# The low part of k in the column scores: 48 rows instead of 96 in the second matmul

## The chip, the cores and the metric

The kernel runs on one core of a Trainium2 chip. The metric is the device time of one execution in microseconds (us), here the median of three runs. The engines are named as in the profile: PE is the matmul engine, PEld its weight loads, DVE, ACT and POOL the vector, scalar and general engines, and SP the engine whose queue (SPq) issues the DMAs.

## The reference

One transformer layer over 16 graphs of 512 nodes with 384 features, in float32, with 8 heads of 48 features. The adjacency matrix of a graph is added to the scores as a bias:

```python
q = split_heads(x @ wq + bq); k = split_heads(x @ wk + bk); v = split_heads(x @ wv + bv)
scores = jnp.einsum('bhqd,bhkd->bhqk', q, k) * scaling
scores = scores + attn_bias[:, None, :, :]
attn = jax.nn.softmax(scores, axis=-1)
ctx = jnp.einsum('bhij,bhjd->bhid', attn, v)
x = _rmsnorm(x + ctx_merged @ wo + bo, alpha1, gamma1)
x = _rmsnorm(x + jax.nn.silu(x @ w1 + b1) @ w2 + b2, alpha2, gamma2)
```

(`ctx_merged` stands for the heads put side by side again.) Around it stands one more residual sum with the layer's input and a layer norm.

## The kernel before

The program has two phases, one after the other: attention for all 16 graphs (`attention_phase`) and the feed-forward part for all 16 (`feed_forward_phase`). Every engine has its own list of instructions, written out by hand in an order that interleaves heads and graphs; engines wait for each other through semaphores. A "batch" is one graph.

Matmuls take operands of type float32r, which hold fewer bits than float32. So an operand is split in two, a high part (the rounded value) and a low part (the rest), and a product is the sum of high times high, high times low and low times high.

For the scores of a head the split is stacked along the rows of the operands (the contraction). `q_rows` holds in rows 0 to 47 the high part of q and in rows 48 to 95 the low part. `k1_rows` holds the high part of k twice, in rows 0 to 47 and 48 to 95. So one matmul over 96 rows gives (q high + q low) times k high. `k2_rows` holds in rows 0 to 47 the low part of k.

Scores are computed twice for each head:

- Row scores (`row_scores`, line 1176): queries on the output's partitions, 96 rows of `q_rows` and `k1_rows`, into the PSUM tile `ps_r`. DVE adds the adjacency tile and takes the negated maximum of each query (`row_maximum`, line 966). SP copies the maxima of a head by a DMA into row 96 of `q_rows` (`relay_maximum`, line 488).
- Column scores (`column_scores`, lines 1186 and 1188): keys on the output's partitions, so that the exponentials can be used as an operand of the next product. For each of the four blocks of 128 keys two matmuls accumulate into one bank of PSUM, `ps_c`. The first takes 97 rows: the 96 rows of `k1_rows` and `q_rows`, and row 96, where `k1_rows` holds ones and `q_rows` the negated maxima. The second adds k low times q high. It takes 96 rows of `k2_rows` and `q_rows`; rows 48 to 95 of `k2_rows` are zeros, so the low part of q that meets them adds nothing. Before the first block of a head PE waits for the relayed maxima (line 1182).

DVE then adds the transposed adjacency tile (line 978), ACT takes the exponential (801) and rounds it to its high part (808), POOL forms the low part (663), and PE multiplies both with the values (`attend`, line 1203). PE also runs the projections of q, k and v of this and the next batch (line 1150). The order of PE's list is that of its `batch` function: pairs of column scores, single row scores, pairs of `attend` and projections of nine matmuls alternate. Between the projection `k1` (line 1309) and the end of a batch's list stand seven pairs of column scores, `(6, 1)` to `(7, 3)`.

The zeros of `k2_rows` are written once, at the start, by a memset on POOL (line 745). All rows of `k2_rows` that hold data are filled by DMAs that SP issues: for the first two heads of the first batch by `stack_first` (line 463), later by `load_rows` (line 482). Before the first `stack_first` SP waits until two memsets have counted up the semaphore `rows_set` (line 625): the one of the ones in `k1_rows` on DVE (line 1095) and the one of the zeros on POOL. POOL itself waits on the same semaphore after its memset (line 746), and then on the DMA of wk (line 750) to split wk (lines 751 and 753).

Matmul operands on PE must sit on the partitions of the rows that they multiply: the 97 rows, the 96 rows and the 128 rows of the other matmuls all start at partition 0.

Of the kernel before, what the change touches and what calls it, by code (L numbers as in the profile page):

```python
# [17 lines left out]
FP32 = mybir.dt.float32  # L18
# [7 lines left out]
DH = D // H  # L26
# [11 lines left out]
PAIR = 2 * DH  # L38
# [66 lines left out]
def wait_past(eng, sem, value):  # L105

    if isinstance(value, int) and value <= 0:
        return
    eng.wait_ge(sem, value)
# [200 lines left out]
def attention_phase(nc, shared, x, xT, adj, adjT, wq, bqT, wk, bkT, wv, bvT, wo, bo, w1, b1T, alpha1, gamma1,  # L310
                    ctx_dram, qk_dram):
    ctx = ExitStack()
    with ctx:  # L313
        def sb(name, shape, dt=FP32):
            return ctx.enter_context(nc.sbuf_tensor(name, shape, dt))

        def pb(name, shape):
            return ctx.enter_context(nc.psum_tensor(name, shape, FP32))

        def sem(name):  # L320
            return ctx.enter_context(nc.semaphore(name))
# [11 lines left out]
        q_rows = sb("q_rows", [P, H, N], FP32R)  # L333
# [3 lines left out]
        k2_rows = sb("k2_rows", [P, H, N], FP32R)  # L337
# [13 lines left out]
        ps_c = [pb(f"ps_c{i}", [P, N]) for i in range(TT)]  # L351
# [11 lines left out]
        rows_set = sem("rows_set")  # L363
# [17 lines left out]
        columns_ready = sem("column_scores_ready")  # L381
# [30 lines left out]
        def score_no(b, h, t):  # L412
            return H * TT * b + TT * h + t + 1
# [25 lines left out]
        def _(sp):  # L439
# [51 lines left out]
            def load_w1(i):  # L491
                raw, src, _, _ = w1_part(i)
                sp.dma_start(raw, src).then_inc(w1_loaded[i], DMA)
# [128 lines left out]
            for t in range(TT):  # L622
                load_adj(0, t)

            sp.wait_ge(rows_set, 2)
            for h in GROUPS[0]:
                stack_first("k", h)
                stack_first("q", h)
# [22 lines left out]
        def _(pool):  # L651
# [14 lines left out]
            def split_w1(i):  # L666
                raw, _, hi, lo = w1_part(i)
                shared.split_w1(pool, raw, hi, lo, w1_loaded[i], W1_ORDER.index(i))
# [73 lines left out]
            pool.affine_select(out=ident[:, :], in_=ident[:, :], compare_op=ALU.not_equal, fill=1.0,  # L742
                               base=0, pattern=[[-1, P]], channel_multiplier=1).then_inc(consts_ready, 1)
            pool.wait_ge(consts_ready, 4)
            pool.memset(k2_rows[0:PAIR, :, :].bitcast(FP32), 0.0).then_inc(rows_set, 1)
            pool.wait_ge(rows_set, 2)
            wk_raw = probs[:, :, :, :].rearrange("p a t n -> p (a t n)")[:, 0:KT * D]\
                .rearrange("p (k n) -> p k n", k=KT)
            wk_hi, wk_lo = w_hi["k"][:, :, REST_COLS], w_lo["k"][:, :, REST_COLS]
# [379 lines left out]
        def _(pe):  # L1129
# [49 lines left out]
            def column_scores(b, h, *kts):  # L1179
                for kt in kts:  # L1180
                    if kt == 0:
                        pe.wait_ge(max_relayed[h % 2], DMA * (H // 2 * b + h // 2 + 1))

                    wait_past(pe, logits_ready, score_no(b, h, kt) - TT)
                    toks = slice(kt * P, (kt + 1) * P)
                    nc.tensor.matmul(ps_c[kt][:, :], lhsT=k1_rows[0:MAX_ROW + 1, h, toks],  # L1186
                                     rhs=q_rows[0:MAX_ROW + 1, h, :], start=True, stop=False)
                    nc.tensor.matmul(ps_c[kt][:, :], lhsT=k2_rows[0:PAIR, h, toks],  # L1188
                                     rhs=q_rows[0:PAIR, h, :], start=False, stop=True).then_inc(columns_ready, 1)

            def attend(b, h, *kts):
                out = ps_g[shared_bank(f"pv{h}")][0:V_COLS, :]
# [28 lines left out]
            def batch(b, first=False, last=False):  # L1221
# [4 lines left out]
                def projection(step):  # L1226
# [13 lines left out]
                    elif last:  # L1240

                        pe.wait_ge(shared.resid1_ready, TT)

                column_scores(b, 0, 0, 1, 2, 3)
                row_scores(b, 2, 0, 1)
                projection("k2")
                if not first:
                    attend(b - 1, 7, 0, 1, 2)
                row_scores(b, 2, 2, 3)
                column_scores(b, 1, 0)  # L1250
                if not first:
                    attend(b - 1, 7, 3)
# [4 lines left out]
                if not first:  # L1257
                    value(1)
                column_scores(b, 1, 1, 2)
                row_scores(b, 3, 2)  # L1260
                if not first:
# [616 lines left out]
```

## Time and profile before

| | us |
|---|---|
| median of 3 runs | 2007.66 (2001.81 to 2012.01) |
| the profiled execution | 2008.74, its span 2007.0 |
| PE busy | 1892.8 (94%) |
| DVE busy | 1356.4 (68%) |
| POOL busy | 1334.9 (67%) |
| ACT busy | 1123.1 (56%) |
| mean granted PE clock | 0.967 of full speed |

The span is the time from the first to the last instruction of the profiled execution; 1.74 us lie around it. Busy shares are averages over two phases with different limits. The granted clock is the share of full speed (2.4 GHz) that the chip allowed PE; its two levels are 1.2 and 2.4 GHz. A matmul's record has a start and a modelled end: successive matmuls overlap in the records, so the distance between two starts tells what one costs in a stream, and the recorded duration is longer than that.

### The profile page before, as it was taken

What the parts mean: (1) busy time and instruction counts of PE and PEld (TensorE: products, weight loads), DVE (VectorE), ACT (ScalarE), POOL (GpSimd) and SP (SyncE); (2) the same over time, 40 slices, a digit from 0 to 9 for tenths busy, and PEclk for the clock granted to TensorE, in tenths of its full rate; (3) what the DMA queues carried; (4) which work ended last, traced back from release to release, by engine and by line L of the source; (5) the groups of instructions that cost most, each with busy time, mean ns of one, the idle gap of its engine ahead of it and who ended that gap; (6) DMA issues with size and microseconds to landing.
All of it is one profiled execution on the core that took longest, in us unless ns stands there. A gap on an engine that the chain in (4) does not pass through costs nothing. (4 is left out here: it accounts for less than half of the span.)

```text
span 2007.0 us, 35573 instructions
## 1 busy us (share of the span) xinstructions
PE 1892.8 (94%) x8800; PEld 1639.8 (82%) x8800; DVE 1356.4 (68%) x2584; ACT 1123.1 (56%) x2101; POOL 1334.9 (67%) x1310
## 2 busy tenths in 40 slices
PE   5899999999999999999887899999999999999998
PEld 4677778777787777877665899999999999999997
DVE  4777768777787777877666665656665656566645
ACT  1777777776777767777556344344433443444433
POOL 1876677776777657767768776666676766666743
PEclk8999999999999999999888999999999999999999
DMA  6667865678655776577724222222211222222011
GB/s 206 176 171 199 230 179 163 177 193 231 191 158 163 199 218 184 169 197 211 205 64 142 75 79 83 84 84 84 83 53 42 77 80 84 84 84 84 16 40 40
DMA packets 167511, 264.89 MB, mean 132 GB/s; under 512 B 31024, under 2 KB 60208, under 8 KB 167472
## 3 DMA queue, kind: packets, MB, share of 16 engines
q1 hardware_dynamic: 167472, 264.44, 45.0%
q8 instruction: 16, 0.26, 0.0%
q14 instruction: 23, 0.19, 0.0%
HBM read 170.86 MB, written 92.27 MB: 131 GB/s over the span
## 5 line engine op out<-in xcount | busy, mean ns | idle before, releaser
L663 POOL TENSOR_TENSOR p_lo<-probs,p_hi 128x512 fp32r<-128x512 f32 x512 | 649.7, 1297 | 307.4 <-ACT p_hi L808 265.9
L966 DVE CUSTOM_DVE_ANT_0 row_logits<-ps_r,adj_s 128x512 f32<-128x512 f32 x512 | 352.5, 688 | 202.1 <-PE ps_r L1176 156.3
L801 ACT ACTIVATE probs<-probs 128x512 f32<-128x512 f32 x512 | 306.3, 623 | 138.2 <-DVE probs L978 138.0
L978 DVE TENSOR_TENSOR probs<-ps_c,adjT_s 128x512 f32<-128x512 f32 x512 | 340.5, 684 | 36.7 <-issue 17.8
L808 ACT ACTIVATE p_hi<-probs 128x512 fp32r<-128x512 f32 x512 | 307.3, 622 | 2.1
L1709 DVE TENSOR_TENSOR h_lo<-hidden,h_hi 128x512 fp32r<-128x512 f32 x192 | 174.3, 910 | 169.2 <-ACT h_hi L1613 169.1
L1186 PE MATMUL ps_c<-q_rows,k_rows 97*128 97x512 f32 x512 | 217.0, 424 | 55.0 <-DMA q_rows<-neg_max 54.7
L1820 PE MATMUL ps_y<-w_hi,h_hi 128*128 128x384 f32 x768 | 257.9, 336 | 0.0
L1820 PE MATMUL ps_y<-w_hi,h_lo 128*128 128x384 f32 x768 | 256.8, 334 | 0.0
L1820 PE MATMUL ps_y<-w_lo,h_hi 128*128 128x384 f32 x768 | 256.8, 334 | 0.0
L1203 PE MATMUL ps_g<-p_hi,v_s 128*112 128x512 f32 x512 | 210.2, 410 | 19.9 <-POOL p_lo L663 18.8
L1774 PE MATMUL ps_h<-in_hi,weights_hi 128*128 128x512 f32 x576 | 225.8, 392 | 0.5 <-PEq L313 0.5
L1774 PE MATMUL ps_h<-in_hi,weights_lo 128*128 128x512 f32 x576 | 225.2, 391 | 0.0
L1774 PE MATMUL ps_h<-in_lo,weights_hi 128*128 128x512 f32 x576 | 224.3, 389 | 0.0
L1188 PE MATMUL ps_c<-q_rows,k_rows 96*128 96x512 f32 x512 | 214.7, 419 | 0.0
L1176 PE MATMUL ps_r<-k_rows,q_rows 96*128 96x512 f32 x512 | 203.8, 429 | 10.6 <-DMA q_rows<-weights_lo 6.7
L1605 ACT ACTIVATE hidden<-ps_h,b_c 128x512 f32<-128x512 f32 x192 | 131.9, 687 | 145.7 <-PE ps_h L1774 145.5
L1203 PE MATMUL ps_g<-p_lo,v_s 128*112 128x512 f32 x512 | 208.1, 406 | 0.0
L1591 ACT ACTIVATE squares<-y 128x384 bf16<-128x384 f32 x64 | 33.5, 524 | 290.9 <-DVE y L1656 290.9
L1176 PEld LDWEIGHTS ps_r<-k_rows,q_rows 96*128 96x128 f32 x512 | 154.2, 311 | 41.6 <-DVE neg_max L966 13.9
L1186 PEld LDWEIGHTS ps_c<-q_rows,k_rows 97*128 97x128 f32 x512 | 102.4, 200 | 87.6 <-issue 36.1
L1820 PEld LDWEIGHTS ps_y<-w_lo,h_hi 128*128 128x128 f32 x768 | 144.2, 188 | 0.0
(118 smaller groups left out, 3825.5 us busy)
## 6 DMA issues: line engine op xcount, KB each, us to landing
ctx_dram<-ctx_stage SPq DMA_DIRECT2D x128, 224.0 KB, 3.0
k_rows<-qk_dram SPq DMA_DIRECT2D x96, 288.0 KB, 6.0
ctx_raw<-ctx_dram SPq DMA_DIRECT2D x15, 1792.0 KB, 7.8
qk_dram<-weights_hi SPq DMA_DIRECT2D x47, 512.0 KB, 2.8
qk_dram<-weights_lo SPq DMA_DIRECT2D x47, 512.0 KB, 3.8
q_rows<-qk_dram SPq DMA_DIRECT2D x64, 288.0 KB, 4.4
adj_s<-in_adj SPq DMA_DIRECT2D x64, 256.0 KB, 5.6
adjT_s<-in_adjT SPq DMA_DIRECT2D x64, 256.0 KB, 4.7
```

What stands on the lines that cost most here:

```text
L663: pool.tensor_tensor(p_lo[:, h % 2, kt, :], probs[:, h % 2, kt, :], p_hi[:, h % 2, kt, :].bitcast(FP32), ALU.subtract).then_inc(p_lo_done, 1)
L801: nc.scalar.activation(probs[:, h % 2, kt, :], probs[:, h % 2, kt, :], ACT.Exp).then_inc(exp_done, 1)
L808: nc.scalar.activation(p_hi[:, h % 2, kt, :], probs[:, h % 2, kt, :], ACT.Copy).then_inc(p_hi_done, 1)
L966: nc.vector.tensor_tensor_reduce(out=row_logits[:, :], in0=ps_r[qt % 2][:, :], in1=adj_s[:, qt, :], scale=-1.0, scalar=BIG, op0=ALU.add, o ...
L978: nc.vector.tensor_tensor(probs[:, h % 2, kt, :], ps_c[kt][:, :], adjT_s[:, kt, :], ALU.add).then_inc(logits_ready, 1)
L1176: nc.tensor.matmul(ps_r[qt % 2][:, :], lhsT=q_rows[0:PAIR, h, qt:N:TT], rhs=k1_rows[0:PAIR, h, :], start=True, stop=True).then_inc(rows_re ...
L1186: nc.tensor.matmul(ps_c[kt][:, :], lhsT=k1_rows[0:MAX_ROW + 1, h, toks], rhs=q_rows[0:MAX_ROW + 1, h, :], start=True, stop=False)
L1188: nc.tensor.matmul(ps_c[kt][:, :], lhsT=k2_rows[0:PAIR, h, toks], rhs=q_rows[0:PAIR, h, :], start=False, stop=True).then_inc(columns_ready, 1)
L1203: last = nc.tensor.matmul(out, lhsT=v_s[:, kt, h, :], rhs=p[:, h % 2, kt, :], start=(kt == 0 and part == 0), stop=(kt == TT - 1 and part = ...
L1709: nc.vector.tensor_tensor(h_lo[:, j, :], hidden[:, j % BUFS, :], h_hi[:, j, :].bitcast(FP32), ALU.subtract).then_inc(h_lo_done, 1)
L1774: last = nc.tensor.matmul(out_ps, lhsT=lhsT, rhs=rhs, start=(n == 0), stop=(n == 3 * len(pairs) - 1))
L1820: end = nc.tensor.matmul(ps_y[t % 2][:, 0:D], lhsT=lhsT, rhs=rhs, start=(n == 0), stop=(n == 3 * JT - 1))
```

## The change

The second matmul of the column scores takes rows 0 to 47 of `k2_rows` and `q_rows` instead of rows 0 to 95 (`DH` is 48, `PAIR` is 96). The memset of zeros on POOL and POOL's wait behind it go, and SP waits for one memset instead of two.

```diff
-            sp.wait_ge(rows_set, 2)
+            sp.wait_ge(rows_set, 1)
...
-            pool.memset(k2_rows[0:PAIR, :, :].bitcast(FP32), 0.0).then_inc(rows_set, 1)
-            pool.wait_ge(rows_set, 2)
...
-                    nc.tensor.matmul(ps_c[kt][:, :], lhsT=k2_rows[0:PAIR, h, toks],
-                                     rhs=q_rows[0:PAIR, h, :], start=False, stop=True).then_inc(columns_ready, 1)
+                    nc.tensor.matmul(ps_c[kt][:, :], lhsT=k2_rows[0:DH, h, toks],
+                                     rhs=q_rows[0:DH, h, :], start=False, stop=True).then_inc(columns_ready, 1)
```

## Rows read from the trace of the kernel before

**Rows 1.** The page's first two parts: busy time by engine, and 40 slices.
```profile
span 2007.0 us, 35573 instructions
PE 1892.8 (94%) x8800; PEld 1639.8 (82%) x8800; DVE 1356.4 (68%) x2584; ACT 1123.1 (56%) x2101; POOL 1334.9 (67%) x1310
...
PE   5899999999999999999887899999999999999998
PEld 4677778777787777877665899999999999999997
DVE  4777768777787777877666665656665656566645
ACT  1777777776777767777556344344433443444433
POOL 1876677776777657767768776666676766666743
PEclk8999999999999999999888999999999999999999
```

**Rows 2.** Windows: stretch, length, busy us by engine (instructions), clock, DMA share, GB/s.
```profile
100.00:1000.00 900.00, 845.95 (x3548) 694.98 (x3548) 674.88 (x1509) 647.51 (x1206) 637.97 (x506) 0.96 0.68 190
...
1081.00:2007.00 926.00, 911.33 (x4752) 840.46 (x4752) 570.86 (x857) 384.19 (x727) 591.44 (x712) 1.00 0.21 72
```

**Rows 3.** Waits of PE from 100 to 1000 us: total us, times, longest.
```profile
PE ps_c L1186 <- DMA q_rows<-neg_max: 47.1, 27, 3.6
PE ps_g L1203 <- POOL p_lo L663: 6.1, 2, 3.7
PE ps_r L1176 <- DVE neg_max L966: 0.3, 1, 0.3
```

**Rows 4.** Groups by line and form: busy us, mean ns | idle us before, releasers.
```profile
L1774 PE MATMUL ps_h<-in_hi,weights_hi 128*128 128x512 f32 x576 | 225.8, 392 | 0.5 <-PEq L313 0.5
L1186 PE MATMUL ps_c<-q_rows,k_rows 97*128 97x512 f32 x512 | 217.0, 424 | 55.0 <-DMA q_rows<-neg_max 54.7 <-DVE probs L978 0.3
L1188 PE MATMUL ps_c<-q_rows,k_rows 96*128 96x512 f32 x512 | 214.7, 419 | 0.0
...
L1774 PEld LDWEIGHTS ps_h<-in_lo,weights_hi 128*128 128x128 f32 x576 | 108.4, 188 | 20.6
L1188 PEld LDWEIGHTS ps_c<-q_rows,k_rows 96*128 96x128 f32 x512 | 103.8, 203 | 21.0
L1186 PEld LDWEIGHTS ps_c<-q_rows,k_rows 97*128 97x128 f32 x512 | 102.4, 200 | 87.6 <-issue 36.1 <-DMA q_rows<-neg_max 30.6 <-DVE probs L978 0.9
L1203 PEld LDWEIGHTS ps_g<-p_lo,v_s 128*112 128x112 f32 x512 | 93.5, 183 | 28.8
```

**Rows 5.** Timeline of PE within a batch: start us, us, instruction, idle before.
```profile
469.18 0.50 PE L1186 MATMUL ps_c<-q_rows,k_rows 97*128 97x512 f32 x1 [0.64 <-DMA q_rows<-neg_max]
469.51 0.40 PE L1188 MATMUL ps_c<-q_rows,k_rows 96*128 96x512 f32 x1
469.75 0.63 PE L1176 MATMUL ps_r<-k_rows,q_rows 96*128 96x512 f32 x2
...
470.68 0.40 PE L1186 MATMUL ps_c<-q_rows,k_rows 97*128 97x512 f32 x1
470.91 0.39 PE L1188 MATMUL ps_c<-q_rows,k_rows 96*128 96x512 f32 x1
471.14 0.40 PE L1203 MATMUL ps_g<-p_hi,v_s 128*112 128x512 f32 x1
```

**Rows 6.** Timeline of PE at the start of the next batch.
```profile
478.90 0.62 PE L1176 MATMUL ps_r<-k_rows,q_rows 96*128 96x512 f32 x1
...
481.88 0.50 PE L1186 MATMUL ps_c<-q_rows,k_rows 97*128 97x512 f32 x1 [2.37 <-DMA q_rows<-neg_max]
482.21 0.43 PE L1188 MATMUL ps_c<-q_rows,k_rows 96*128 96x512 f32 x1
482.45 0.62 PE L1186 MATMUL ps_c<-q_rows,k_rows 97*128 97x512 f32 x1
482.87 0.63 PE L1188 MATMUL ps_c<-q_rows,k_rows 96*128 96x512 f32 x1
```

**Rows 7.** Timelines of SP and DVE ahead of that start.
```profile
469.43 0.33 SPq L447 DMA_DIRECT2D adj_s<-in_adj  x1
...
476.06 0.69 DVE L966 CUSTOM_DVE_ANT_0 row_logits<-ps_r,adj_s 128x512 f32<-128x512 f32 x1 [1.52 <-DMA adj_s<-in_adj]
...
476.84 0.48 SPq L488 DMA_DIRECT2D q_rows<-neg_max  x1
```

**Rows 8.** Timeline of the first 18 us, POOL and SP.
```profile
2.04 3.51 POOL L745 MEMSET k_rows<- 96x4096 f32 x1
...
5.72 2.89 SPq L447 DMA_DIRECT2D adj_s<-in_adj  x4
...
11.85 1.70 POOL L751 CAST weights_hi<-probs 128x768 fp32r<-128x768 f32 x1 [6.31 <-DMA probs<-in_wk]
...
13.61 1.90 SPq L463 DMA_DIRECT2D k_rows<-weights_hi  x3
```

## The prediction

> **What bounds the kernel now.** I read the page's slices first. PE is at nine tenths or more in nearly all of the 40, in both phases, while DVE, ACT and POOL never stay there [rows 1]. A busy PE in the records is not PE at its peak, because the records overlap; so next I looked at the distance between starts. In the middle of an attention batch the starts of three matmuls of 512 columns lie at 470.68, 470.91 and 471.14: 0.23 us each, although each record lasts 0.39 to 0.40 us [rows 5]. PE takes the next matmul about 0.16 us ahead of the recorded end of the last one, and the weight load of about 0.2 us [rows 4] costs nothing beside it. Attention is therefore a stream on PE, in which a matmul costs its distance between starts. Third, the waits: from 100 to 1000 us PE waits 47.1 us for the relayed maxima, in 27 places, and hardly for anything else [rows 3]. Fourth, the windows: over the same 900 us the granted clock averages 0.96; in the feed-forward phase it is 1.00 [rows 2]. What a change in attention adds to PE's stream lands in the time, apart from what these waits take up. The feed-forward phase is not touched.
>
> **The change part by part.**
>
> The count of matmuls stays at 512 pairs [rows 4] (16 batches, 8 heads, 4 key blocks), and each still streams 512 columns past 128 columns of weights.
>
> Fewer rows alone are worth nothing: weight loads of 97 rows take 200 ns, of 96 rows 203 ns, of 128 rows 188 ns (this one at the full clock throughout), and only the one with 112 instead of 128 columns is a little shorter, 183 ns [rows 4]. Nor do the matmuls go by rows: 128 rows by 512 columns take 392 ns at the full clock, 96 rows 0.39 to 0.40 us [rows 4, 5]. I take 0 us for it.
>
> The memset of zeros goes, 3.51 us of POOL from 2.04 us on. POOL then waits anyway until 11.85 us for wk's DMA; SP, which waits for the zeros, issues adjacency loads from 5.72 to 8.61 us and its first stack load only at 13.61 us, when the projected k is there [rows 8]. The cover is 8 us in SP's case, so the gain is 0 us. No DMA is added or moved. What is queued behind the waits that go loses nothing.
>
> What may cost something is the place of the 48 rows in the array. Every matmul of this trace has 96, 97 or 128 rows [rows 4]; none has fewer, so none shows what PE does between a matmul that needs the whole height of the array and one that half of its 128 rows would hold. I suppose that PE empties its pipeline at each such border. Each of the 512 low matmuls stands between two tall ones (97 rows before, 97, 96 or 128 behind), so there are 1024 borders. Price of one, from rows:
>
> - The tail. The next matmul may then not start ahead of the end of the last: 0.39 instead of 0.23 us, 0.16 us [rows 5].
> - The weight load. It isn't prefetched beside the last matmul either. The row nearest to it is a matmul that starts on an empty PE: behind the wait that ends at 469.18 the next start comes at 469.51, 0.33 us later instead of 0.23; 0.10 us more [rows 5].
>
> Together 0.26 us, times 1024: 266 us. The lower bound of a border is 0 (no emptying; a border can't speed up its neighbours, but see the second rival for a gain further on). The upper is the tail and the whole of a weight load, 0.16 + 0.19 = 0.35 us [rows 4, 5], 358 us in all. I take 0.26 because an emptied PE is what the row at 469.18 shows; both ends stay in the range.
>
> The rule behind this supposition is in the Trainium skill, "TensorEngine Tiling (Array Packing)", Key Properties: a change of tiling mode, not merely of tile, drains the TensorE; its Performance Considerations give a contraction of up to 64 rows to 2x row tiling. No run so far shows either. By it, the change costs the sum above; if no mode were changed it would cost nothing.
>
> What takes up part of it. At the start of a batch PE waits, here 2.37 us, for the maxima [rows 6]. The wait goes back to transfers: the last adjacency tile was issued at 469.43, DVE could use it only at 476.06, the relay was issued at 476.84, and PE went on at 481.88 [rows 6, 7]. While these transfers run, PE's list holds seven pairs of column scores behind the projection k1, whose stored result SP's loads follow. Seven pairs at 2 x 0.26 us more are 3.6 us, more than 2.37. So PE arrives later and these waits should nearly go: up to 47 us [rows 3]. With them goes the slow clock behind them. After 2.37 us of idling the matmuls from 482.45 on lie 0.42 us apart, the 1.2 GHz level; after 0.64 us of it they keep 0.23 to 0.24 [rows 5, 6], so emptying for 0.26 us should not lower the clock. A mean of 0.96 from levels 1 and 0.5 is 8% of 900 us, 72 us, at the lower level; the same work at the upper one takes 36 us less [rows 2]. Together 83 us come back.
>
> Net: 266 - 83 = 183 us. The profiled execution took 2008.74 us (span 2007.0 [rows 1] and 1.74 around it), so 2192 us; from the median of the runs, 2007.66, which is 1.1 us less, 2191. I give 2190.
>
> **The rivals.**
>
> The border is cheaper. If the weight load is still prefetched and only the tail is paid, the gross is 164 us and the net some 81 us: 2090. If only the load is exposed, 0.10 x 1024 = 102 us gross, 19 us net, 2027. For it: a modelled end says little of when the array is really empty. Against it: nothing, the trace doesn't show a border.
>
> Faster: the border costs less than what it gives back. It is one mechanism, at the start of each batch: a small delay of PE fills the wait for the maxima, which was lost time, and the clock stays up, as it did behind the 0.64 us wait [rows 5]. At 47 us of borders (0.046 us each) the waits are just filled and the 36 us of clock remain as a gain: 1972. It decides at 83 / 1024 = 0.081 us a border; below that the change wins. For it: the waits are there and the clock falls behind them [rows 6]. Against: half of the tail alone is already 0.08 us, and the waits shorten only as far as transfers don't move along with PE.
>
> No change: PE doesn't treat 48 rows differently, as it doesn't 97 and 96 and 128 [rows 4], and the memset was hidden: 2008, give or take the spread of the three runs. The Trainium skill, "TensorE: Matmul & The Clock Gate", Why this matters for your kernels, says that a single matmul of 32 rows takes the same time as one of 128; taken alone that rule gives 2008 as well. Here the low matmul is never alone but alternates with tall ones, and no row shows such an alternation.
>
> Slower still: no wait is given back for its clock (the emptying keeps the activity of PE low, and the clock stays at 0.96 or less) and a whole weight load is exposed: 358 - 47 = 311 us, 2319.
>
> **How the numbers follow.** Full borders, 2090 to 2310 around 2190: 0.55, and above that 0.03. Cheap borders, 2030 to 2090: 0.25. No change: 0.10. Faster by the returned waits: 0.07. The range from 2030 to 2310 leaves out 0.07 + 0.10 + 0.03 = 0.20. Faster by over 0.5% 0.07, within 0.5% 0.10, slower by over 0.5% 0.83; 0.5%, 10 us, is about what a measurement of this kernel can tell from no change, the three runs being 10 us apart.
>
> **What would show it.** In the changed kernel's timeline, the distance from line 1186's start to 1188's, and from 1188's to the next: 0.49 us each in the full case, 0.39 with the tail alone, 0.33 with the load alone, 0.23 with no border. The weight load of 1188 would start at the end of 1186's matmul instead of beside it. The waits for the maxima over 100 to 1000 us (that stretch reaches fewer batches then) should fall far below 47 us and the granted clock rise towards 1.00. The feed-forward phase should keep its length, 926 us at clock 1.00 [rows 2], and the first stack load on SP its place at 13.6 us. The prediction is wrong if the starts keep 0.23 us, if the waits for the maxima stay as they are although the borders cost their 0.26 us, or if the clock drops in the column scores.

## The result, and the profile after

The changed kernel takes 2212.21 us (median of 4 runs), the kernel before 2006.56: a ratio of 1.1027, interval 1.0984 to 1.1071. The forecast was 2190, from 2030 to 2310. In the profiled executions the span grew from 2007.0 to 2217.1 us, by 210.1 us.

The whole difference lies in attention. The feed-forward phase now starts at 1291 us and is as long as before, 926 us [rows 2]; the window from 1295 us below leaves out its first matmuls. Windows of the changed kernel (columns as in [rows 2]):

```profile
100.00:1000.00 900.00, 885.47 (x2961) 582.93 (x2961) 569.71 (x1255) 549.90 (x1006) 526.69 (x417) 0.93 0.56 157
100.00:1200.00 1100.00, 1078.01 (x3593) 707.66 (x3592) 694.66 (x1527) 669.05 (x1223) 650.32 (x516) 0.92 0.57 159
1295.00:2217.00 922.00, 907.55 (x4736) 837.29 (x4734) 568.95 (x853) 381.04 (x723) 590.46 (x709) 0.99 0.21 71
```

In 900 us of attention PE now runs 2961 matmuls where it ran 3548 [rows 2], though it counts as busy for longer. The granted clock did not rise with fewer waits, it fell, from 0.96 to 0.93.

The timeline of PE shows why (start, duration, instruction; the lines have moved up by two, so 1184 is the matmul with 97 rows and 1186 the one with 48):

```profile
488.49 0.40 PE L1201 MATMUL ps_g<-p_lo,v_s 128*112 128x512 f32 x1
488.72 0.39 PE L1184 MATMUL ps_c<-q_rows,k_rows 97*128 97x512 f32 x1
489.04 0.49 PE L1186 MATMUL ps_c<-q_rows,k_rows 48*128 48x512 f32 x1
489.46 0.48 PE L1201 MATMUL ps_g<-p_hi,v_s 128*112 128x512 f32 x1
489.78 0.39 PE L1201 MATMUL ps_g<-p_lo,v_s 128*112 128x512 f32 x1
490.01 0.40 PE L1201 MATMUL ps_g<-p_hi,v_s 128*112 128x512 f32 x1
```

Starts that lay 0.23 us apart [rows 5] lie 0.32 (97 rows to 48), 0.42 (48 to the next) and 0.32 apart; then the stream is back at 0.23. That is 0.37 us more for one low matmul with its two borders. The weight loads of the same stretch tell the parts (PEld; idle before, and what ended it):

```profile
488.49 0.19 PEld L1184 LDWEIGHTS ps_c<-q_rows,k_rows 97*128 97x128 f32 x1
489.04 0.18 PEld L1186 LDWEIGHTS ps_c<-q_rows,k_rows 48*128 48x128 f32 x1 [0.36 <-issue]
489.46 0.17 PEld L1201 LDWEIGHTS ps_g<-p_hi,v_s 128*112 128x112 f32 x1 [0.24 <-POOL p_lo L663]
489.56 0.18 PEld L1201 LDWEIGHTS ps_g<-p_lo,v_s 128*112 128x112 f32 x1
```

The load of 97 rows starts at 488.49, with the matmul ahead of it, and is hidden. The load of 48 rows starts only at 489.04, with its own matmul, and so does the load behind it, at 489.46. So at each border a tail of 0.09 us passes first (0.32 instead of 0.23), and then the load, about 0.10 us of which is exposed (0.42 instead of 0.32, and the 0.32 behind the border).

Some waits of PE shrank. Over the whole span the wait for the maxima went from 54.7 us [rows 4] to 24.4, and all waits of PE together from 106 to 65:

```profile
PE ps_c L1184 <- DMA q_rows<-neg_max: 24.4, 10, 7.0
PE ps_g L1201 <- POOL p_lo L663: 11.8, 7, 4.3
```

The clock is the surprise. Head 2's call covers four key blocks, eight matmuls with a border at each. Before it PE streams without a gap:

```profile
297.05 0.34 PE L1148 MATMUL ps_g<-weights_hi,in_lo 128*128 128x384 f32 x1
297.22 0.39 PE L1184 MATMUL ps_c<-q_rows,k_rows 97*128 97x512 f32 x1
297.54 0.49 PE L1186 MATMUL ps_c<-q_rows,k_rows 48*128 48x512 f32 x1
...
299.69 0.50 PE L1184 MATMUL ps_c<-q_rows,k_rows 97*128 97x512 f32 x1
300.11 0.59 PE L1186 MATMUL ps_c<-q_rows,k_rows 48*128 48x512 f32 x1
300.64 0.81 PE L1174 MATMUL ps_r<-k_rows,q_rows 96*128 96x512 f32 x1
301.25 0.63 PE L1201 MATMUL ps_g<-p_hi,v_s 128*112 128x512 f32 x1
```

At the end of the call the records lengthen, and windows over these stretches give the granted clock, 1.00 and then 0.57:

```profile
296.00:300.00 4.00, 4.00 (x15) 2.34 (x13) 3.13 (x8) 2.63 (x7) 2.86 (x3) 1.00 0.08 9
300.00:304.00 4.00, 4.00 (x10) 2.52 (x9) 2.58 (x6) 1.92 (x4) 3.49 (x3) 0.57 0.00 0
```

No wait stands ahead of this drop; in the kernel before, the one shown stood behind a wait [rows 6]. The clock's record in the two traces says the same of the others. Between 100 and 1000 us the kernel before has 16 drops to the lower level, each at a wait of 1.6 us or more. The changed kernel has 22; 8 of them are at waits, and 14 have no wait near and stand behind three or four pairs of column scores in a row.

### The profile page after: what moved, and what is told of

It reads as the page before. It is cut to its first block and busy times, and to the rows that moved or that the text cites. A ratio compares the mean times of both kernels' runs of the same rounds, so it can differ in the third digit from the quotient of the medians.

```text
span 2217.1 us, 35572 instructions
## 1 busy us (share of the span) xinstructions
PE 2144.7 (97%) x8800; PEld 1648.8 (74%) x8800; DVE 1369.0 (62%) x2584; ACT 1135.5 (51%) x2101; POOL 1334.5 (60%) x1309
## 5 line engine op out<-in xcount | busy, mean ns | idle before, releaser
L1186 PE MATMUL ps_c<-q_rows,k_rows 48*128 48x512 f32 x512 | 271.0, 529 | 0.0
L1184 PE MATMUL ps_c<-q_rows,k_rows 97*128 97x512 f32 x512 | 239.4, 468 | 24.4 <-DMA q_rows<-neg_max 24.4
L1174 PE MATMUL ps_r<-k_rows,q_rows 96*128 96x512 f32 x512 | 241.1, 504 | 8.1 <-DMA q_rows<-weights_lo 6.6
L1201 PE MATMUL ps_g<-p_hi,v_s 128*112 128x512 f32 x512 | 232.4, 454 | 11.8 <-POOL p_lo L663 11.8
L1186 PEld LDWEIGHTS ps_c<-q_rows,k_rows 48*128 48x128 f32 x512 | 99.0, 193 | 169.6 <-issue 169.6
L1201 PE MATMUL ps_g<-p_lo,v_s 128*112 128x512 f32 x512 | 217.7, 425 | 0.0
```

Of the source, the lines that this page charges most:

```text
L1174: nc.tensor.matmul(ps_r[qt % 2][:, :], lhsT=q_rows[0:PAIR, h, qt:N:TT], rhs=k1_rows[0:PAIR, h, :], start=True, stop=True).then_inc(rows_re ...
L1186: nc.tensor.matmul(ps_c[kt][:, :], lhsT=k2_rows[0:DH, h, toks], rhs=q_rows[0:DH, h, :], start=False, stop=True).then_inc(columns_ready, 1)
L1201: last = nc.tensor.matmul(out, lhsT=v_s[:, kt, h, :], rhs=p[:, h % 2, kt, :], start=(kt == 0 and part == 0), stop=(kt == TT - 1 and part = ...
```

## The experiments

**Does the height of the array decide, or the number of rows?** Two kernels differ from the one before in one number. The rows kept beside the 48 of data are some of its zeros, and memset and waits stay.

```diff
-lhsT=k2_rows[0:PAIR, h, toks], rhs=q_rows[0:PAIR, h, :]
+lhsT=k2_rows[0:64, h, toks], rhs=q_rows[0:64, h, :]     # the other kernel: 0:65
```

> The kernel before, its low matmul with 64 rows (48 of data, 16 of zeros); memset and waits kept. Theory 'border' (a matmul that fits into half of the array's 128 rows makes PE empty itself before and after, about 0.18 us each in the trace of after, and crowded borders lower the clock): 64 rows still fit, so as after, 2212 us, within 10, low matmuls 0.42 to 0.43 us apart from their neighbours. Rival 'rows' (the cost grows with each row left out): 32 of 48 rows left out, 2006 + 2/3 of 206 = 2143 us. If the memset mattered, the time would differ from after by more than the runs' spread.

> The kernel before, its low matmul with 65 rows. 'Border': 65 rows don't fit into half of the array, no border, 2006 us within 10, starts 0.23 us apart, clock 0.967. 'Rows': 31 of 48 rows left out, 2006 + 31/48 of 206 = 2139 us.

With 64 rows: 2211.63 us, 1.1028 (1.0993 to 1.1064). With 65 rows: 2012.65 us, 1.0032 (1.0015 to 1.0049). One row makes the difference of 199 us. Timeline with 64 rows:

```profile
484.63 0.50 PE L1188 MATMUL ps_c<-q_rows,k_rows 64*128 64x512 f32 x1
485.06 0.49 PE L1186 MATMUL ps_c<-q_rows,k_rows 97*128 97x512 f32 x1
485.49 0.50 PE L1188 MATMUL ps_c<-q_rows,k_rows 64*128 64x512 f32 x1
```

and with 65:

```profile
467.33 0.39 PE L1188 MATMUL ps_c<-q_rows,k_rows 65*128 65x512 f32 x1
467.56 0.40 PE L1186 MATMUL ps_c<-q_rows,k_rows 97*128 97x512 f32 x1
467.79 0.40 PE L1188 MATMUL ps_c<-q_rows,k_rows 65*128 65x512 f32 x1
```

Starts 0.43 us apart against 0.23. The rival 'rows' falls: it wanted 2143 and 2139. As the 64-row kernel keeps the memset and its waits and takes the time of the changed kernel within a microsecond, these are worth nothing that can be measured (the runs of either kernel spread over some 11 us). The 65-row kernel is 0.3% slower than the kernel before, a small difference whose interval leaves out 1; its cause is open.

**Is it paid per border or per low matmul?** The changed kernel, with another order within a call: first all matmuls of 97 rows, then all of 48. The banks are separate, so only the order changes. A control does the same with 96 rows.

```diff
 for kt in kts:
     ...  # waits as before
     nc.tensor.matmul(ps_c[kt], lhsT=k1_rows[0:97, h, toks], rhs=q_rows[0:97, h, :], start=True, stop=False)
-    nc.tensor.matmul(ps_c[kt], lhsT=k2_rows[0:48, h, toks], rhs=q_rows[0:48, h, :], start=False, stop=True)
+for kt in kts:
+    ...  # toks of this block
+    nc.tensor.matmul(ps_c[kt], lhsT=k2_rows[0:48, h, toks], rhs=q_rows[0:48, h, :], start=False, stop=True)
```

> The changed kernel, but within each call of column_scores first all 97-row matmuls, then all 48-row ones. 40 borders a batch instead of 64, 640 instead of 1024; same matmuls. 'Border': 640 x 0.18 = 115 us gross, some 30 us of waits returned, and the runs of four pairs no longer lower the clock: 2090 us (2070 to 2115), and 0.23 us between two 48-row matmuls in a row. 'Rows' or any price per low matmul: 2212 us as after.

> Control for the grouped order: the kernel before with that order and 96 rows. No border in either; all theories: 2006 us within 10. A difference would have to be taken off the grouped 48-row run.

Grouped with 48 rows: 2123.93 us, 1.0562 (1.053 to 1.0594); the control: 2003.2 us, 0.9973 (0.9955 to 0.9992), so the order by itself costs nothing. The same 512 low matmuls cost 88 us less with 640 borders than with 1024: the price is per border, not per matmul. In the trace two matmuls of 48 rows in a row start 0.23 us apart, like two of full height. The size was missed: 2124 lies above the 2070 to 2115. The forecast left out some 22 us of exposed loads behind borders (the row scores in the next section). It also took the clock as before; over 100 to 1000 us it was 0.95 (before 0.96). And waits for the maxima were still 36.6 us instead of some 25.

**What does a border cost by itself?** The feed-forward phase has no waits and a clock of 1.00 [rows 2]. In the kernel before, some matmuls of its first product now take 64 of their 128 rows; the kernel leaves out the other half of those parts of the product.

```diff
+rows = slice(0, 64 if n % 3 == 2 else P)     # sparse: n == 5
-last = nc.tensor.matmul(out_ps, lhsT=lhsT, rhs=rhs, ...)
+last = nc.tensor.matmul(out_ps, lhsT=lhsT[rows, :], rhs=rhs[rows, :], ...)
```

> The kernel before; in the feed-forward phase's first product (line 1774) every third matmul takes 64 of its 128 rows, so half of that low part is left out. 576 such matmuls, 1152 borders, in a stream that has no waits and a clock of 1.00. 'Border': 1152 x 0.18 = 207 us, 2214 us, and above that if two borders in three matmuls lower the clock. Rival 'the loss is the clock and the waits of attention, not the border itself': 2006 us within 15.

> As the dense one, but only one of the nine matmuls of a sum takes 64 rows (half of that part left out): 192 matmuls, 384 borders. 'Border' with the price at full clock: 384 x 0.18 = 69 us, 2075 us, clock as before. If the clock falls at sparse borders as well: over 2100. Rival 'not the border itself': 2006 within 10.

Dense, 1152 borders: 2234.23 us against 2005.71 for the kernel before, 1.1113 (1.1064 to 1.1161), 228.5 us or 0.198 us a border. Sparse, 384 borders: 2084.32 us, 1.0371 (1.0328 to 1.0414), 78.6 us or 0.205 a border; both a little above the 0.18 expected. The rival that the loss in attention is only the clock and the waits falls. Timeline of the sparse kernel, one low matmul in an undisturbed stream:

```profile
1499.61 0.39 PE L1775 MATMUL ps_h<-in_hi,weights_hi 128*128 128x512 f32 x1
1499.84 0.39 PE L1775 MATMUL ps_h<-in_lo,weights_hi 128*128 128x512 f32 x1
1500.15 0.50 PE L1775 MATMUL ps_h<-in_hi,weights_lo 64*128 64x512 f32 x1
1500.58 0.50 PE L1775 MATMUL ps_h<-in_hi,weights_hi 128*128 128x512 f32 x1
1500.92 0.39 PE L1775 MATMUL ps_h<-in_lo,weights_hi 128*128 128x512 f32 x1
1501.14 0.40 PE L1775 MATMUL ps_h<-in_hi,weights_lo 128*128 128x512 f32 x1
```

0.31, 0.43, 0.34 and then 0.22: the pattern of attention. The clock stays: 1.00 from 1100 to 2000 us, in the dense kernel too.

**Do crowded borders lower the clock?** First in the feed-forward phase, with every second matmul of a sum cut to 64 rows (`n % 2 == 1` in the edit above).

> The kernel before; in the feed-forward phase's first product (line 1774) every second matmul of a sum of nine takes 64 of its 128 rows (half of those parts left out): 4 of 9, 768 matmuls, 1536 borders, nearly every matmul at one, as in the changed kernel's runs of four pairs, but with no wait near. Theory 'crowded borders lower the clock': the granted clock of this phase falls below 1.00 and the time goes past 2007 + 1536 x 0.20 = 2314 us by 20 us or more. Rival 'only idle waits lower it': clock 1.00 there, 2314 us within 15.

2381.86 us, 1.1839 (1.177 to 1.1907): 373 us more than the kernel before, 66 us more than 1536 borders at 0.20. In four of the five runs the clock over the whole span was 0.923 to 0.940, in the fifth lower still; in those of the kernel before it was 0.963 to 0.970. Windows of the profiled execution (clock 0.923):

```profile
1100.00:2300.00 1200.00, 1200.00 (x4344) 795.31 (x4343) 490.15 (x777) 353.96 (x673) 515.42 (x666) 0.91 0.15 50
...
1602.00:1630.00 28.00, 28.00 (x47) 12.89 (x47) 3.66 (x5) 6.59 (x10) 8.14 (x8) 0.51 0.18 63
```

and the timeline into the drop:

```profile
1601.42 0.49 PE L1775 MATMUL ps_h<-in_lo,weights_hi 64*128 64x512 f32 x1
1601.84 0.50 PE L1775 MATMUL ps_h<-in_hi,weights_lo 128*128 128x512 f32 x1
1602.18 0.58 PE L1775 MATMUL ps_h<-in_hi,weights_hi 128*128 128x512 f32 x1
1602.69 0.79 PE L1775 MATMUL ps_h<-in_lo,weights_hi 64*128 64x512 f32 x1
1603.42 0.80 PE L1775 MATMUL ps_h<-in_hi,weights_lo 128*128 128x512 f32 x1
```

PE never waits here (1200 of 1200 us busy), and still the clock falls to 0.51, the 1.2 GHz level; the starts in the rows above are then up to 0.73 us apart instead of 0.43. That only idle waits lower the clock is refuted.

Then in attention, with the number of borders held: two kernels between the changed and the grouped one. In one only the two calls per batch that cover four blocks are grouped, in the other only the calls of two blocks. Either has 832 borders.

```diff
+together = [kts] if len(kts) == TT else [(kt,) for kt in kts]    # the other: len(kts) < TT
+for group in together:   # all matmuls of 97 rows of a group, then all of 48
```

> The changed kernel; only in the two calls per batch that cover four blocks do the 97-row matmuls come first and then the 48-row ones. 52 borders a batch, 832 in all, none crowded over four pairs. Price of borders alone: 2212 - 192 x 0.20 = 2174 us. 'Crowded borders lower the clock': the drop inside the call for head 2 goes as well, 2125 to 2155 us.

> The complement: the calls of two blocks are grouped, the calls of four alternate as in the changed kernel. Also 52 borders a batch, 832 in all, but the crowded ones stay. Price of borders alone: 2174 us, the same as the kernel with only the fours grouped. 'Crowded borders lower the clock': 2165 to 2185 us, at least 20 us above that kernel, with drops of the clock inside the call for head 2.

Fours grouped: 2148.9 us, 1.0709 (1.0663 to 1.0756). Others grouped, fours alternating: 2188.86 us, 1.089 (1.0839 to 1.0941), 4 us above what was expected. 40 us apart at the same count. Windows of the two, first the kernel with the fours grouped:

```profile
100.00:1000.00 900.00, 877.70 (x3166) 600.81 (x3165) 607.03 (x1341) 586.26 (x1074) 560.74 (x443) 0.97 0.62 169
```

and with the others grouped:

```profile
100.00:1000.00 900.00, 868.29 (x3004) 585.98 (x3004) 577.28 (x1273) 558.83 (x1022) 531.86 (x420) 0.93 0.57 158
```

A clock of 0.97 against 0.93, for 162 matmuls more in the same 900 us. Over the span the clock was 0.956 to 0.967 in all runs of the first and 0.943 to 0.949 in all runs of the second. The waits for the maxima differ too, 31.3 against 44.3 us over the span, so not all of the 40 us is the clock. The starts in the two traces tell the parts: of the 56 us between the two profiled spans, 42 are time lost at the lower level and 16 are waits, with 2 us the other way. (The first of these executions was the fastest of its kernel, hence 56 and not 40.)

The places of the drops fit. From 100 to 1000 us all 9 drops of the kernel with the fours grouped are at waits. With the fours alternating there are 21, and 9 of them have no wait near; each of these 9 is at a call of four blocks, as here at the one for head 2, from 294.12 to 297.52 us:

```profile
293.00:297.00 4.00, 4.00 (x15) 2.24 (x13) 3.13 (x8) 2.68 (x6) 3.21 (x3) 1.00 0.12 16
297.00:301.00 4.00, 4.00 (x11) 2.72 (x10) 2.47 (x6) 1.81 (x4) 3.60 (x3) 0.57 0.00 0
```

**The waits for the maxima as a reserve.** The low part doesn't need the maxima. So the low matmuls can open the sum, and PE waits only then:

```diff
+for kt in kts:
+    ...  # wait for the bank
+    nc.tensor.matmul(ps_c[kt], lhsT=k2_rows[0:96, h, toks], rhs=q_rows[0:96, h, :], start=True, stop=False)
 for kt in kts:
     ...  # wait for the relayed maxima, then the 97 rows, start=False, stop=True
```

> The kernel before with 96 rows; within each call of column_scores the low matmuls come first (they open the sum), and only then PE waits for the relayed maxima and runs the 97-row ones. The low part doesn't read row 96. Theory 'the waits for the maxima are lost time': four low matmuls, 0.93 us, move into the wait at a batch's start, one into each other such wait, and some clock falls behind it disappear: 1975 to 1998 us. Rival (the maxima come later by as much, because the chain to them starts on PE): 2006 us within 10.

> The changed kernel (48 rows) with the low matmuls first in each call: 640 borders, as grouped, and the low matmuls ahead of the wait for the maxima. 'Border': the time of the grouped 48-row kernel less what the same order saves at 96 rows, so some 10 to 30 us below it. 'Price per low matmul': 2212.

With 96 rows: 1979.01 us, 0.9869 (0.9822 to 0.9915), faster than both kernels. With 48 rows: 2073.38 us, 1.0325 (1.028 to 1.0369), 51 us below the grouped order, more than the 10 to 30 expected. By the starts in the two traces, whose spans differ by 54 us, 27 us are the clock and 9 waits; 17 us are shorter distances at the full clock, as the row scores now stand behind a matmul of 97 rows and no longer at a border. In the 96-row kernel the waits for the maxima are 35.9 us over the span instead of 54.7 and the clock over 100 to 1000 us is 0.98:

```profile
100.00:1000.00 900.00, 857.46 (x3666) 703.62 (x3664) 699.94 (x1566) 671.21 (x1250) 658.38 (x522) 0.98 0.69 195
```

This bears out the reserve that the forecast saw in these waits: 47 us of waits and 36 of clock. Filling part of it gave 27 us.

## Why the prediction came out as it did

The direction, the emptying at the borders and the range held, and the net of 183 us stands against 206 measured. But the sum came near through two errors that partly cancel: the borders cost less than forecast, and the clock took time where it was to give some back. That 2190 lies so near 2212 is in part luck. One of the prediction's own signs of being wrong came true, a clock that drops in the column scores.

- *No gain from fewer rows or from the memset.* Held: 64 rows with the memset take the time of 48 without.
- *PE empties at 1024 borders.* Held, and paid per border: 65 rows have none, grouping saves with their count. The Trainium skill, "TensorEngine Tiling (Array Packing)", Key Properties, says that a change of tiling mode drains the engine. The step between 64 and 65 rows and 0.20 us a border agree. The Trainium skill, "TensorE: Matmul & The Clock Gate", Why this matters for your kernels, says that a single matmul of 32 rows takes the time of one of 128. Matmuls of 48 rows among themselves agree, at 0.23 us; a single one among full ones costs 0.37 us (above) to 0.39 us (sparse kernel) more.
- *The tail, 0.16 us.* This term was too large: 0.09 us. I had taken the whole overlap of two records; their ends are modelled, and the next matmul starts ahead of the recorded end even at a border (489.04 against 488.72 + 0.39). So the starts lay 0.32 and 0.42 us apart, not the 0.49 of the full case.
- *The exposed load, 0.10 us.* Held, where it was read from a start on an emptied PE [rows 5]. Tail and load are 0.19 us; by themselves in the feed-forward phase a border measures 0.20.
- *The waits, 47 us back.* Partly: the waits for the maxima gave 30 us over the span, those for POOL 7 (18.8 to 11.8), all together 41. The step argued that seven delayed pairs outlast the transfers, but between 100 and 1000 us 14.5 us of waits for the maxima were left, at 8 places.
- *The clock, 36 us back.* This step failed, in its sign. I read from a 0.64 us wait that kept the clock that 0.26 us of emptying could not lower it. One such gap does not, a row of them does: over 100 to 1000 us 0.96 became 0.93, and the alternating feed-forward kernel shows it without any wait. Over the span the mean went from 0.967 to 0.940; with levels of 1 and 0.5 that is 132 us at the lower level before and 266 after.

The parts can be measured, as both profiled executions run the same 8800 matmuls in the same order and each distance between two starts has its partner in the other trace. Distances at the full clock give 213 us for the borders, against 266 forecast. In the rows above 1024 borders at half of 0.37 us are 190; the rest comes where the tall matmul behind a border is a row score. Its strided weight load (0.31 us instead of 0.19) is exposed, and the next start comes 0.46 instead of 0.32 us later (from 481.25 to 481.71 in the timeline below), 0.14 us more, at some 160 places, 22 us. The waits are 41 us shorter. What the lower level costs, that is the distances in it above those of the same neighbours at the full clock, went from 56 to 105 us, 49 more. Some 11 us more came back, half of them at starts behind waits. 213 - 41 + 49 - 11 = 210, the 210.1 between the spans. So the forecast had the borders 53 us too dear, and of the 83 us that were to come back only 3 did. The rows:

```profile
480.82 0.50 PE L1186 MATMUL ps_c<-q_rows,k_rows 48*128 48x512 f32 x1
481.25 0.62 PE L1174 MATMUL ps_r<-k_rows,q_rows 96*128 96x512 f32 x1
481.71 0.40 PE L1148 MATMUL ps_g<-in_hi,weights_hi 128*128 128x512 f32 x1
```

The rivals. No change and a dearer border (2319) did not happen; a cheaper border did, but not at the 2027 or 2090 worked out, as the clock took back what it saved; a gain from filled waits needs an edit that fills them for nothing, as the low matmuls ahead of the wait do.

## What to carry to other kernels

Rows of zeros in a matmul can be worth their place: among their like, matmuls of 96 rows stream as fast as those of 48, and what counts is whether the matmul stays above 64 rows among neighbours that use the whole array. Where short matmuls can't be avoided, put them side by side, since the price is per border (0.20 us here, a matmul of 512 columns costing 0.23). And when PE waits for one operand, let it first run the part of the sum that doesn't need it.

## What was not expected of the hardware

Borders without any wait can take PE's clock to its lower level: in the feed-forward phase, with two borders in three matmuls the clock stayed at 1.00 from 1100 us on, with nearly every matmul at a border it fell to a mean of 0.91, in one stretch to 0.51 for 28 us. And the recorded end of a matmul is late as a mark of a free array: the short matmul at 489.04 started 0.32 us after the start of one whose record lasts 0.39.
